# History tiles turned by VectorE in 32x32 blocks and moved by SyncE's DMA queue, in place of TensorE transposes (a recommender kernel with attention)

## The chip, the cores and the metric

One core of one Trainium2 chip. The metric is the device time of one execution in microseconds (us), the median of several runs. Profiles are of single executions, with times from the start of the span, which runs from the first to the last instruction of the program.

## The reference, cut to what matters

512 rows, each with a history of 200 items and a 0/1 mask. An item is a row of 128 numbers: 64 from `mat_table`, 64 from `cat_table` (1000 rows). A small network scores each item of the history against the row's own item; the scores, through a softmax, weigh the items into one vector for each row. A batch-normed network on top gives two outputs for each row.

```
cur  = concat(mat_table[mid], cat_table[cat])                      # 512 x 128
hist = concat(mat_table[historical_mid], cat_table[historical_cat])  # 512 x 200 x 128
comb = concat(cur, hist, cur - hist, cur * hist)
h = sigmoid(comb @ lau_w1 + lau_b1)      # 256
h = sigmoid(h @ lau_w2 + lau_b2)         # 128
aw = (h @ lau_w3 + lau_b3)
scores = softmax(where(mask == 1, aw, NEG)) * mask
lau = sum(scores * hist);  hmean = sum(mask * hist) / sum(mask)
x = bn(concat(u, cur, lau, hmean)) ... three layers with batch norm and leaky relu
```

The products are in float32, and everything behind `comb` is done for masked-in items alone.

## The kernel before, in words

At the start the rows are sorted by the count of their items, and the items that the mask keeps are packed to the front. Then the kernel runs over 32 *units* of 16 rows. A unit has 13 tiles of 128 items by 128 numbers; it is cut into four *quarters* of 4, 3, 3 and 3 tiles (`SORTED.tiles`), in each of which the four rows of a quarter stand side by side in groups of 32 partitions. There are 128 quarters in all. A tile holds items on the partitions: partition 32 g + s, tile u is item 32 u + s of group g's row.

Each engine runs the same list of *ticks* (`walk`), one for each quarter t and `LAG` more behind the last; in tick t it does one stage for quarter t, another for quarter t - 1, and so on (`t.ago(k)`). The code of the program is written out for all 128 quarters. A second plan (`GENERAL`) is for inputs that do not fit the first; it is not taken here. The order of the work on an engine is the order of the code in its `tick`; engines meet at semaphores.

For a quarter q:
- GpSimd (`gather_loop`, L506) gathers the rows of a tile from `mat_table`, and from `cat_table` for part of the tiles, one indirect DMA for each tile and table, into `hist` (ring of four units). A slot is free when its unit is pooled (L511).
- For the other tiles of a quarter (one or two, `products()`) the table row of the category is made by TensorE: SyncE loads the category ids of the items into `cat_rows` on all partitions (`spread_loop`, L422, load at L429, eight loads ahead), VectorE compares them with 1000 ids (`one_hot`, L1188), and TensorE multiplies that with three bfloat16 parts of `cat_table` into the bank `ps_hist` (L699); VectorE adds the three parts into `hist` (L1164, `cats_taken`).
- One tick later TensorE turns the tiles with an identity matrix into the same bank `ps_hist` (L668), after `gathered` and `cats_taken`, and ScalarE copies them to `hist_t` with the items grouped by row (L898, `hist_taken`). `hist_t` has room for two units. TensorE's next products into `ps_hist` wait for `hist_taken` (L696).
- Two ticks later TensorE does the first layer (L642) with weights `w_row` that VectorE makes for each row (L1217); ScalarE applies tanh (L887). Three ticks later come the second layer (L686) and its tanh (L907), four ticks later the scores (L654). Softmax (ticks 7 and 8) and pooling (L677, tick 8) are done once a unit.

The lines around the transposes, as they stand before:

```
wait(pe, gathered[z.slot][z.a], z.arrived())
wait(pe, cats_taken, z.q + 1)
for k, u in enumerate(plan.tiles[z.a]):
    last = pe.transpose(ps_hist[:, k * P:(k + 1) * P], hist[:, z.slot, u, :], ident[:, :])
last.then_inc(hist_flipped, 1)
```

When the last quarter is scored and pooled, the network on top runs (L606, L827, L839), and SyncE stores 512 x 2 results (L496).

Of the kernel before, what the change touches and what calls it, by code (L numbers as in the profile page):

```python
# [28 lines left out]
LAG = 6  # L29
# [76 lines left out]
def rec_kernel(nc, r_uid, r_mid, r_cat, r_historical_mid, r_historical_cat, r_mask, user_table,  # L106
# [10 lines left out]
    with ctx:  # L117
# [8 lines left out]
        def sem(name):  # L126
            return ctx.enter_context(nc.semaphore(name))
# [212 lines left out]
        hist_flipped = sem("hist_flipped")  # L340
        hist_taken = sem("hist_taken")
# [36 lines left out]
        LOADED_MLP = 16 * 15  # L378
        CONSTS = 7
# [42 lines left out]
        def spread_loop(sp, plan):  # L422
            per_unit = plan.tiles[3].stop

            def tick(t):
                count = t.products()
                wait(sp, one_hot_ready, t.q - LOADS + 1)
                tiles = cat_slots[plan.halves][bass.ds(t.n * per_unit + (plan.tiles[t.a].stop - count), count), :]
                sp.dma_start(cat_rows[:, t.load, 0:count * P],  # L429
                             tiles.rearrange("(a t) s -> a (t s)", a=1).broadcast_to([KP, count * P]))\  # L430
                  .then_inc(cats_loaded[t.load], 16)

            def store(turn, first, last):
                sp.wait_ge(small_ready, turn + 1)
                for g in range(G):
                    rows = cat_slots[1].rearrange("(s k) (g c) -> s k g c", s=S, g=G)[first:last, :, g, :]
                    sp.dma_start(rows, cat_small[W * g + first:W * g + last, turn, 0:per_unit * W].rearrange(
                        "s (k c) -> s k c", c=W)).then_inc(cat_stored, 16)
                sp.wait_ge(cat_stored, 16 * G * (turn + 1))

            if plan.halves == 1:
                store(0, 0, SINCE[1])
            else:
# [7 lines left out]
            for t in range(4 * SINCE[1] if plan.halves == 1 else 4 * plan.peel):  # L451
                tick(At(plan, 0, t))
            if plan.halves == 1:
                store(1, SINCE[1], S)
                for t in range(4 * SINCE[1], 4 * S):
                    tick(At(plan, 0, t))
                return
            with sp.Fori(4 * plan.peel // BODY, 4 * plan.units // BODY) as i:
                for j in range(BODY):
                    tick(At(plan, i, j))  # L460
# [165 lines left out]
        def tensor_loop(pe, plan):  # L626
# [4 lines left out]
            def tick(t):  # L631
                z = t.ago(2)
                if z.within:

                    wait(pe, hist_taken, z.q + 1)
                    wait(pe, w_row_ready, z.q + 1)
                    for m in range(M1):
                        wait(pe, t1_ready, M1 * (z.q - 1) + m + 1)
                        at = 0
                        for g in range(G):  # L640
                            first, width = plan.windows[z.a][g]
                            last = pe.matmul(ps_z1[0][m][:, at:at + width], w_row[:, z.two, g, m * P:(m + 1) * P],  # L642
                                             hist_t[:, z.pair, g, first:first + width], start=True, stop=True)
                            at += width
                        last.then_inc(z1_done, 1)
                z = t.ago(4)
# [12 lines left out]
                if isinstance(t.q, int) and t.q == quarters + 3:  # L659

                    mlp1(pe, 0, (1,))
                    mlp1(pe, 1, (0,))
                z = t.ago(1)
                if z.within:
# [5 lines left out]
                z = t.ago(8)  # L670
# [9 lines left out]
                z = t.ago(3)  # L680
# [8 lines left out]
                z = t.ago(9)  # L689
# [14 lines left out]
                if isinstance(t.q, int) and t.q == quarters + 2:  # L704
# [154 lines left out]
        def scalar_loop(act, plan):  # L859
            per_unit = plan.tiles[3].stop  # L860
            hist_t = hist_pair(plan)
# [12 lines left out]
            def tick(t):  # L874
                if isinstance(t.q, int) and t.q == 5:
                    std(act, 0, 2, 1)
                z = t.ago(2)
# [14 lines left out]
                z = t.ago(1)  # L892
                if z.within:

                    wait(act, hist_flipped, z.q + 1)
                    wait(act, z1_done, M1 * (z.q - z.a - 4 * (plan.pairs - 1)))
                    tiles = plan.tiles[z.a]
# [4 lines left out]
                z = t.ago(3)  # L902
# [6 lines left out]
                z = t.ago(7)  # L909
# [5 lines left out]
                z = t.ago(8)  # L915
                if z.a == 0 and z.within:
# [3 lines left out]
                    after = t.ago(8 - 4 * plan.ring)  # L920
# [230 lines left out]
        def vector_loop(dve, plan):  # L1151
# [5 lines left out]
            def tick(t):  # L1157
                z = t.ago(1)
                if z.within:

                    count, last = z.products(), plan.tiles[z.a].stop
                    wait(dve, cats_done, z.q + 1)
                    wait(dve, pooled, z.n - plan.ring + 1)
                    dve.tensor_reduce(hist[:, z.slot, last - count:last, E:D],  # L1164
                                      ps_hist[:, 0:count * 3 * E].rearrange("p (u a e) -> p u e a", a=3, e=E),
                                      AX.X, ALU.add).then_inc(cats_taken, 1)
                z = t.ago(8)
                if z.a == 0 and z.within:
# [13 lines left out]
                    dve.transpose(weights[:, 0:width], exps[:, 0:width]).then_inc(weights_ready, 1)  # L1182
                if t.within:
# [14 lines left out]
                z = t.ago(7)  # L1198
# [12 lines left out]
                z = t.ago(1)  # L1211
# [9 lines left out]
                z = t.ago(9)  # L1221
# [213 lines left out]
```

## Time and profile before

| | us |
|---|---|
| runs | 841.10, 845.92, 837.96; median 841.1 |
| profiled execution | 844.41, span 842.6 |
| PE busy in the span | 791.6 (94%) |
| DVE / ACT / POOL busy | 638.9 / 443.6 / 588.4 |

PE is TensorE, DVE is VectorE, ACT is ScalarE, POOL is GpSimd, SP is SyncE. The busy time of PE is modelled, since matmuls are pipelined, so a PE at 100% may still hold short waits. POOL's busy time leaves out the step between two gathers, which the profile calls "issue". A letter q behind an engine's name (SPq) means its queue of DMAs.

### The profile page before, as it was taken

What the parts mean: (1) busy time and instruction counts of PE and PEld (TensorE: products, weight loads), DVE (VectorE), ACT (ScalarE), POOL (GpSimd) and SP (SyncE); (2) the same over time, 40 slices, a digit from 0 to 9 for tenths busy, and PEclk for the clock granted to TensorE, in tenths of its full rate; (3) what the DMA queues carried; (4) which work ended last, traced back from release to release, by engine and by line L of the source; (5) the groups of instructions that cost most, each with busy time, mean ns of one, the idle gap of its engine ahead of it and who ended that gap; (6) DMA issues with size and microseconds to landing.
All of it is one profiled execution on the core that took longest, in us unless ns stands there. A gap on an engine that the chain in (4) does not pass through costs nothing.

```text
span 842.6 us, 20609 instructions
## 1 busy us (share of the span) xinstructions
PE 791.6 (94%) x7279; PEld 621.5 (74%) x7279; DVE 638.9 (76%) x2192; ACT 443.6 (53%) x1461; POOL 588.4 (70%) x667
## 2 busy tenths in 40 slices
PE   3569999999999999999999999999999999999995
PEld 2247777778878887888788788788878887777632
DVE  8579999866777777777877777787777777777435
ACT  4117555544555555555555655556555556665512
POOL 7377777777777777777777777777777777777200
PEclk9979999999999999999999999999999999999968
DMA  7132232433422333333333343333333222222100
GB/s 172 24 58 35 34 38 35 39 34 41 40 41 36 40 40 39 39 39 40 39 39 40 41 37 40 41 36 40 39 40 38 36 37 38 37 30 28 11 1 1
DMA packets 45867, 32.63 MB, mean 39 GB/s; under 512 B 19109, under 2 KB 35389, under 8 KB 45757
## 3 DMA queue, kind: packets, MB, share of 16 engines
q0 software_dynamic: 19072, 19.57, 24.4%
q1 hardware_dynamic: 26541, 11.25, 5.5%
q8 instruction: 61, 1.00, 0.5%
q14 instruction: 49, 0.40, 0.2%
q10 hardware_dynamic: 144, 0.41, 0.1%
HBM read 31.07 MB, written 0.11 MB: 37 GB/s over the span
## 4 chain that ended last, share of the span: by engine, by line
POOL 68%; issue 22%; PE 7%; DVE 1%; DMA 1%; ACT 0%; POOLq 0%; DVEq 0%
POOL hist L503 66%; PE ps_z L606 2%; PE ps_z L686 1%; POOL own_tok L503 1%; PE ps_hist L777 1%; PE ps_z L642 1%; DMA own_tok<-in_L_rec_cat_table,own_idx 1%; PE ps_z L618 0%; DMA hist<-in_L_rec_mat_table,idx_ring 0%; PE ps_z L827 0%; DVE t L1377 0%; PE ps_hist L699 0%; PE ps_pool L677 0%; DVE bn_raw L1040 0%; PE ps_z L782 0%
## 5 line engine op out<-in xcount | busy, mean ns | idle before, releaser
L503 POOL DMA_INDIRECT hist<-in_L_rec_mat_table,idx_ring x416 | 401.9, 966 | 138.9 <-issue 126.5
L887 ACT ACTIVATE t<-ps_z,z_bias 128x102 f32<-128x102 f32 (+12 forms) x1024 | 257.5, 363 | 193.2 <-PE ps_z L642 193.2
L642 PE MATMUL ps_z<-hist_t,w_row 128*128 128x102 f32 (+12 forms) x2048 | 250.7, 276 | 1.4 <-issue 1.3
L642 PEld LDWEIGHTS ps_z<-hist_t,w_row 128*128 128x128 f32 x2048 | 238.8, 192 | 2.9 <-issue 2.5
L1188 DVE TENSOR_SCALAR one_hot<-cat_rows,cat_id 125x256 bf16<-125x256 f16 (+1 forms) x1024 | 214.2, 298 | 4.7 <-DMA cat_rows<-cat_slots 4.7
L1217 DVE SCALAR_TENSOR_TENSOR w_row<-w_raw,cur_t,ps_z 128x256 f32<-128x256 f32 x512 | 210.7, 471 | 0.0
L699 PEld LDWEIGHTS ps_hist<-cat_part,one_hot 125*128 125x128 bf16 x1984 | 169.0, 99 | 51.8 <-issue 47.3
L686 PE MATMUL ps_z<-t,w_sb 128*128 128x403 f32 (+3 forms) x512 | 204.6, 523 | 0.0
L503 POOL DMA_INDIRECT hist<-in_L_rec_cat_table,idx_ring x168 | 164.9, 982 | 51.2 <-issue 51.2
L699 PE MATMUL ps_hist<-cat_part,one_hot 125*128 125x192 bf16 x1984 | 186.1, 247 | 10.6 <-DVE one_hot L1188 7.5
L1164 DVE TENSOR_REDUCE hist<-ps_hist 128x128 f32<-128x384 f32 (+1 forms) x128 | 69.7, 544 | 115.6 <-PE ps_hist L699 114.5
L907 ACT ACTIVATE t<-ps_z,z_bias 128x462 f32<-128x462 f32 (+3 forms) x128 | 77.9, 609 | 125.9 <-PE ps_z L686 125.9
L686 PEld LDWEIGHTS ps_z<-t,w_sb 128*128 128x128 f32 x512 | 87.6, 191 | 47.7 <-issue 30.2
L898 ACT ACTIVATE hist_t<-ps_hist 128x384 f32<-128x384 f32 (+1 forms) x128 | 72.4, 566 | 16.7 <-PE ps_hist L668 16.7
L668 PE MATMUL ps_hist<-ident,hist 128*128 128x128 f32 x416 | 73.3, 289 | 3.0 <-DMA hist<-in_L_rec_mat_table,idx_ring 2.4
L668 PEld LDWEIGHTS ps_hist<-ident,hist 128*128 128x128 f32 x416 | 43.2, 141 | 24.0 <-issue 16.9
L654 PE MATMUL ps_soft<-t,w_alt 128*32 128x102 f32 (+12 forms) x1024 | 49.7, 265 | 0.5 <-ACT t L907 0.5
L677 PE MATMUL ps_pool<-hist,weights 128*32 128x128 f32 x832 | 34.3, 278 | 5.9 <-DVE weights L1182 5.9
L677 PEld LDWEIGHTS ps_pool<-hist,weights 128*32 128x32 f32 x832 | 25.5, 109 | 12.2 <-issue 10.9
L654 PEld LDWEIGHTS ps_soft<-t,w_alt 128*32 128x32 f32 x1024 | 20.2, 108 | 14.1 <-ACT t L907 1.4
L1207 DVE CUSTOM_DVE_ANT_0 neg_scores<-ps_soft,mask_term 128x416 f32<-128x416 f32 x32 | 18.9, 591 | 14.2 <-PE ps_soft L654 7.1
L1228 DVE COPY pooled_t<-ps_pool 128x16 f32<-128x16 f32 x64 | 8.5, 181 | 26.2 <-PE ps_pool L693 26.2
(173 smaller groups left out, 374.4 us busy)
## 6 DMA issues: line engine op xcount, KB each, us to landing
cat_rows<-cat_slots SPq DMA_DIRECT2D x120, 62.5 KB
hist<-in_L_rec_mat_table,idx_ring POOLq DMA_INDIRECT x416, 3.3
hist<-in_L_rec_cat_table,idx_ring POOLq DMA_INDIRECT x168, 2.7
mw<-in_L_rec_mlp_w SPq DMA_DIRECT2D x1, 768.0 KB
w_raw<-in_L_rec_lau_w SPq DMA_DIRECT2D x1, 512.0 KB, 5.4
mw<-in_L_rec_mlp_w SPq DMA_DIRECT2D x1, 512.0 KB
tok_raw<-in_r_mask ACTq DMA_DIRECT2D x1, 400.0 KB, 3.3
tok_raw<-in_r_historical_mid SPq DMA_DIRECT2D x1, 400.0 KB, 4.1
```

What stands on the lines that cost most here:

```text
L503: pool.indirect_dma_start(dst, None, table[:, :], bass.IndirectOffsetOnAxis(idx, axis=0)).then_inc(done, 16)
L642: last = pe.matmul(ps_z1[0][m][:, at:at + width], w_row[:, z.two, g, m * P:(m + 1) * P], hist_t[:, z.pair, g, first:first + width], start= ...
L654: last = pe.matmul(ps_soft[W * g:W * (g + 1), first:first + width], w3_alt[:, :, :].rearrange("p i x -> p (i x)"), t2[:, z.two, at:at + wi ...
L668: last = pe.transpose(ps_hist[:, k * P:(k + 1) * P], hist[:, z.slot, u, :], ident[:, :])
L686: last = pe.matmul(ps_z2[:, 0:total], w2_sb[:, m, :], t1[:, z.two, m, 0:total], start=(m == 0), stop=(m == M1 - 1))
L699: last = pe.matmul(ps_hist[:, u * 3 * E:(u + 1) * 3 * E], one_hot[:, t.two, chunk, u * P:(u + 1) * P], cat_part[:, chunk, :, :].rearrange( ...
L887: last = act.activation(t1[:, z.two, m, at:at + width], ps_z1[0][m][:, at:at + width], ACT.Tanh, scale=0.5, bias=z1_bias[:, m, bass.ds(z.r ...
L898: act.activation(hist_t[:, z.pair, :, W * tiles.start:W * tiles.stop].rearrange("p g (u c) -> p u g c", c=W), ps_hist[:, 0:P * len(tiles)] ...
L907: act.activation(t2[:, z.two, 0:total], ps_z2[:, 0:total], ACT.Tanh, bias=z2_bias[:, :], scale=0.25).then_inc(t2_ready, 1)
L1164: dve.tensor_reduce(hist[:, z.slot, last - count:last, E:D], ps_hist[:, 0:count * 3 * E].rearrange("p (u a e) -> p u e a", a=3, e=E), AX.X ...
L1188: last = dve.tensor_scalar(one_hot[:, t.two, chunk, 0:count * P], cat_rows[:, t.load, 0:count * P], cat_id[0:KP, chunk:chunk + 1], None, A ...
L1217: last = dve.scalar_tensor_tensor(out=w_row[:, z.two, g, :], in0=w_prod, scalar=cur_t[:, bass.ds(z.row(g), 1)], in1=ps_base[:, 0:H1], op0= ...
```

## The change

TensorE's transposes and ScalarE's copies are gone. VectorE, right behind its reduction, turns every tile of the quarter in blocks of 32x32 (`dve.transpose`, 128 partitions at once) into a buffer `blocks`: `x0` and `own_tok` in turn, two tensors that are free at that time. In a block the items are then along the free dimension, but all four groups' and all four parts of the 128 numbers stand on the wrong partitions. SyncE moves them: for each part j of the 128 numbers and each group g one DMA takes 32 partitions (32 g on) to 32 partitions of `hist_t` (32 j on), 16 a quarter. TensorE's first layer waits for the 16 DMAs by `hist_moved[a]` (one semaphore for each quarter of a unit) and runs a tick later than before; every later stage moves a tick too (`LAG` 7 for 6). VectorE waits, before it fills a buffer, for the moves out of it two quarters earlier. The stage for softmax's end stands ahead of the reduction on VectorE; on TensorE the scores stand ahead of the first layer. SyncE's second store of `cat_small` stands earlier in its queue.

```diff
-LAG = 6
+LAG = 7
...
+        MOVES = 16 * G * (D // W)
...
+        def blocks(plan, t):
+
+            home = x0[:, 3, P if plan.halves == 1 else 0:] if t.two else own_tok[:, :, :].rearrange("p c d -> p (c d)")
+            return home[:, 0:P * len(plan.tiles[t.a])]
...
+            def move(t):
+
+                tiles, size = plan.tiles[t.a], W * len(plan.tiles[t.a])
+                wait(sp, blocks_ready, t.q + 1)
+                sp.nop(nofuse=True)
+                wait(sp, z1_done, M1 * (t.q - t.a - 4 * (plan.pairs - 1)))
+                sp.nop(nofuse=True)
+                for j in range(D // W):
+                    for g in range(G):
+                        sp.dma_start(hist_t[W * j:W * (j + 1), t.pair, g, W * tiles.start:W * tiles.stop],
+                                     blocks(plan, t)[W * g:W * (g + 1), size * j:size * (j + 1)])\
+                          .then_inc(hist_moved[t.a], 16)
...
+            for t in range(4 * plan.peel):
+                if plan.halves == 1 and t == SPREAD[1] + 2 + LOADS:
+                    store(1, SINCE[1], S)
+                if plan.halves == 1 and t == 4 * SINCE[1]:
+                    sp.wait_ge(cat_stored, 16 * G * 2)
+                if t >= LOADS:
+                    move(At(plan, 0, t - LOADS))
                 tick(At(plan, 0, t))
...
+            for t in range(quarters - LOADS, quarters):
+                move(At(plan, 0, t))
...
-                z = t.ago(2)
+                z = t.ago(3)
                 if z.within:
-                    wait(pe, hist_taken, z.q + 1)
+                    wait(pe, hist_moved[z.a], MOVES * (z.n + 1))
                     wait(pe, w_row_ready, z.q + 1)
...
-                z = t.ago(1)
-                if z.within:
-                    wait(pe, gathered[z.slot][z.a], z.arrived())
-                    wait(pe, cats_taken, z.q + 1)
-                    for k, u in enumerate(plan.tiles[z.a]):
-                        last = pe.transpose(ps_hist[:, k * P:(k + 1) * P], hist[:, z.slot, u, :], ident[:, :])
-                    last.then_inc(hist_flipped, 1)
...
                     wait(pe, one_hot_ready, t.q + 1)
-                    wait(pe, hist_taken, t.q)
+                    wait(pe, cats_taken, t.q)
...
-                    act.activation(hist_t[:, z.pair, :, W * tiles.start:W * tiles.stop].rearrange(
-                        "p g (u c) -> p u g c", c=W),
-                        ps_hist[:, 0:P * len(tiles)].rearrange("p (u g c) -> p u g c", g=G, c=W),
-                        ACT.Copy).then_inc(hist_taken, 1)
...
+                    tiles = plan.tiles[z.a]
+                    wait(dve, gathered[z.slot][z.a], z.arrived())
+                    wait(dve, hist_moved[(z.a - 2) % 4], MOVES * (z.ago(2).n + 1))
+                    wait(dve, cats_taken, z.q + 1)
+                    dve.nop(nofuse=True)
+                    dve.transpose(blocks(plan, z).rearrange("p (j u c) -> p u j c", j=D // W, c=W),
+                                  hist[:, z.slot, tiles.start:tiles.stop, :].rearrange("p u (j c) -> p u j c", c=W))\
+                       .then_inc(blocks_ready, 1)
```

SyncE's order before, in the middle of the program: after four stores of category ids (`cat_slots`), one load of `cat_rows` for each quarter, each behind the one-hot step that frees its buffer.

```order
L437 DMA cat_slots<-cat_small 104x1x32 x4
L429 DMA cat_rows<-cat_slots 125x256 x32
L437 DMA cat_slots<-cat_small 312x1x32 x4
L429 DMA cat_rows<-cat_slots 125x256 x80
L429 DMA cat_rows<-cat_slots 125x128 x2
L429 DMA cat_rows<-cat_slots 125x256 x2
```

SyncE's order now, at the second four stores and for the quarters behind them (`own_tok` and `x`, that is `x0`, are the two block buffers; 32x96 is three tiles, 32x128 four).

```order
L457 DMA cat_slots<-cat_small 312x1x32 [waits small_ready]
L457 DMA cat_slots<-cat_small 312x1x32 x3
L449 DMA hist_t<-own_tok 32x96 [waits blocks_ready,z1_done]
L449 DMA hist_t<-own_tok 32x96 x15
L436 DMA cat_rows<-cat_slots 125x256 [waits one_hot_ready]
L449 DMA hist_t<-x 32x96 [waits blocks_ready,z1_done]
L449 DMA hist_t<-x 32x96 x15
L436 DMA cat_rows<-cat_slots 125x256 [waits one_hot_ready]
```

Between two loads of `cat_rows` there now stand 16 moves, the first of them behind VectorE's transpose.

TensorE's order before, one tick: first layer, scores, transposes, second layer, products.

```order
L642 MATMUL ps_z_0_1<-hist_t,w_row 128x91 [waits t1_ready]
L642 MATMUL ps_z_0_1<-hist_t,w_row 128x95
L642 MATMUL ps_z_0_1<-hist_t,w_row 128x96 x2
L654 MATMUL ps_soft<-t,w_alt 32x102 [waits t2_ready]
L654 MATMUL ps_soft<-t,w_alt 32x106 x2
L654 MATMUL ps_soft<-t,w_alt 32x107
L668 MATMUL ps_hist<-ident,hist 128x128 [waits cats_taken,gathered3_2]
L668 MATMUL ps_hist<-ident,hist 128x128 x2
L686 MATMUL ps_z<-t,w_sb 128x462 [waits t2_ready,t1_ready]
L686 MATMUL ps_z<-t,w_sb 128x462
L699 MATMUL ps_hist<-cat_part,one_hot 128x192 [waits hist_taken,one_hot_ready]
L699 MATMUL ps_hist<-cat_part,one_hot 128x192 x15
```

TensorE's order now, one tick: scores, first layer, second layer, products.

```order
L666 MATMUL ps_soft<-t,w_alt 32x96 x2
L681 MATMUL ps_z_0_0<-hist_t,w_row 128x102 [waits t1_ready,w_row_ready,hist_moved3]
L681 MATMUL ps_z_0_0<-hist_t,w_row 128x106 x2
L681 MATMUL ps_z_0_0<-hist_t,w_row 128x107
L681 MATMUL ps_z_0_1<-hist_t,w_row 128x102 [waits t1_ready]
L681 MATMUL ps_z_0_1<-hist_t,w_row 128x106 x2
L681 MATMUL ps_z_0_1<-hist_t,w_row 128x107
L705 MATMUL ps_z<-t,w_sb 128x403 [waits t2_ready,t1_ready]
L705 MATMUL ps_z<-t,w_sb 128x403
L712 MATMUL ps_pool<-stack,pooled_rows 128x32 [waits rows_ready]
L718 MATMUL ps_hist<-cat_part,one_hot 128x192 [waits cats_taken,one_hot_ready]
L718 MATMUL ps_hist<-cat_part,one_hot 128x192 x15
```

The transposes into `ps_hist` are gone from between scores and second layer, the first layer waits for a DMA semaphore, and the products wait for VectorE's reduction rather than for ScalarE's copy.

## Rows read from the trace of the kernel before

**Rows 1.** The page, chain that ended last, by engine.

```profile
POOL 68%; issue 22%; PE 7%; DVE 1%; DMA 1%; ACT 0%; POOLq 0%; DVEq 0%
```

**Rows 2.** Waits of POOL: us in total, times, longest us.

```profile
POOL hist L503 <- issue: 177.7, 583, 0.3
```

**Rows 3.** Busy time by stretch, an early one and one unit in the middle.

```profile
core 0: us, PE busy (x) PEld busy (x) DVE busy (x) ACT busy (x) POOL busy (x), PEclk, DMA share, GB/s
60.00:100.00 40.00, 35.51 (x319) 28.36 (x320) 39.06 (x116) 24.14 (x74) 31.16 (x30) 1.00 0.27 35
...
400.00:422.70 22.70, 22.70 (x220) 18.46 (x219) 17.59 (x62) 13.03 (x44) 17.21 (x19) 1.00 0.30 38
```

**Rows 4.** Timeline at the end: POOL's last gather, PE's last transposes.

```profile
784.34 0.94 POOL L503 DMA_INDIRECT hist<-in_L_rec_mat_table,idx_ring  x1 [0.30 <-issue]
...
788.41 0.55 PE L668 MATMUL ps_hist<-ident,hist 128*128 128x128 f32 x3
```

**Rows 5.** DMA issues: count, KB each, median us to landing.

```profile
hist<-in_L_rec_mat_table,idx_ring POOLq DMA_INDIRECT x416, 3.3
...
out<-in_order SPq DMA_DIRECT2D x1, 4.0 KB, 1.4
```

**Rows 6.** Waits of SP's DMA queue: us in total, times, longest us.

```profile
SPq L429 <- DVE one_hot L1188: 640.4, 117, 9.5
```

**Rows 7.** Groups by line: busy us, mean ns of one, idle before.

```profile
L1164 DVE TENSOR_REDUCE hist<-ps_hist 128x128 f32<-128x384 f32 (+1 forms) x128 | 69.7, 544 | 115.6 <-PE ps_hist L699 114.5
...
L898 ACT ACTIVATE hist_t<-ps_hist 128x384 f32<-128x384 f32 (+1 forms) x128 | 72.4, 566 | 16.7 <-PE ps_hist L668 16.7
L668 PE MATMUL ps_hist<-ident,hist 128*128 128x128 f32 x416 | 73.3, 289 | 3.0 <-DMA hist<-in_L_rec_mat_table,idx_ring 2.4
...
L1182 DVE STREAM_TRANSPOSE weights<-exps 128x416 f32<-128x416 f32 x32 | 19.6, 611 | 3.4
```

**Rows 8.** Timeline of SP's queue, the first loads: start us, us.

```profile
0.76 0.41 SPq L465 DMA_DIRECT2D own_raw<-in_r_uid  x1
1.22 0.44 SPq L465 DMA_DIRECT2D own_raw<-in_r_mid  x1
1.70 0.43 SPq L465 DMA_DIRECT2D own_raw<-in_r_cat  x1
2.17 0.43 SPq L467 DMA_DIRECT2D tok_raw<-in_r_historical_mid  x1
```

**Rows 9.** The same queue, two loads of 64 partitions.

```profile
6.54 0.57 SPq L476 DMA_DIRECT2D bn<-in_L_rec_bn_g  x1
...
13.80 0.48 SPq L482 DMA_DIRECT2D mw<-in_L_rec_mlp_w  x1
```

**Rows 10.** The same queue: eight first loads of cat_rows, four stores, the result.

```profile
41.72 3.54 SPq L429 DMA_DIRECT2D cat_rows<-cat_slots  x8
...
194.20 3.26 SPq L437 DMA_DIRECT2D cat_slots<-cat_small  x4
...
840.74 0.38 SPq L496 DMA_DIRECT2D out<-in_order  x1
```

**Rows 11.** The load of cat_rows by its line: ns min/median/max, first and last start.

```profile
L429 SPq DMA_DIRECT2D cat_rows<-cat_slots x128: 249/250/722, 41.7 to 739.6; - x128
```

**Rows 12.** Timeline of PE: the first transposes, the last first layer.

```profile
54.38 0.66 PE L668 MATMUL ps_hist<-ident,hist 128*128 128x128 f32 x4
...
791.25 1.93 PE L642 MATMUL ps_z<-hist_t,w_row 128*128 128x102 f32 x16
```

**Rows 13.** Busy time by stretch near the end, columns as in rows 3.

```profile
800.00:805.00 5.00, 3.26 (x32) 2.02 (x32) 1.69 (x6) 1.93 (x4) 0.00 (x0) 0.84 0.00 0
805.00:810.00 5.00, 5.00 (x6) 1.00 (x4) 3.28 (x11) 0.57 (x2) 0.00 (x0) 0.50 0.00 0
820.00:825.00 5.00, 3.20 (x8) 1.24 (x7) 4.22 (x22) 2.04 (x4) 0.00 (x0) 1.00 0.00 0
```

More of the change, by code:

```diff
@@ L339, in rec_kernel @@
         cats_taken = sem("cats_taken")
-        hist_flipped = sem("hist_flipped")
-        hist_taken = sem("hist_taken")
+        blocks_ready = sem("blocks_ready")
+        hist_moved = [sem(f"hist_moved{a}") for a in range(4)]
         w_row_ready = sem("w_row_ready")
@@ L423, in spread_loop @@
             per_unit = plan.tiles[3].stop
+            hist_t = hist_pair(plan)
             def tick(t):
@@ L450, in spread_loop @@
                 sp.wait_ge(cat_stored, 16 * G * 2)
-            for t in range(4 * SINCE[1] if plan.halves == 1 else 4 * plan.peel):
-                tick(At(plan, 0, t))
[L453 to L460, printed above, removed]
+            quarters = 4 * plan.units
+            for t in range(4 * plan.peel):
[5 more added lines that the diff above has]
+                    move(At(plan, 0, t - LOADS))
+                tick(At(plan, 0, t))
+            if plan.peel < plan.units:
+                with sp.Fori(4 * plan.peel // BODY, quarters // BODY) as i:
+                    for j in range(BODY):
+                        move(At(plan, i, j).ago(LOADS))
+                        tick(At(plan, i, j))
+            for t in range(quarters - LOADS, quarters):
+                move(At(plan, 0, t))
         @block.sync
@@ L631, in tick @@
             def tick(t):
-                z = t.ago(2)
-                if z.within:
-                    wait(pe, hist_taken, z.q + 1)
[L636 to L646, printed above, removed]
+                z = t.ago(5)
                 if z.within:
@@ L658, in tick @@
                     last.then_inc(scores_done, 1)
-                if isinstance(t.q, int) and t.q == quarters + 3:
+                z = t.ago(3)
+                if z.within:
+                    wait(pe, hist_moved[z.a], MOVES * (z.n + 1))
+                    wait(pe, w_row_ready, z.q + 1)
+                    for m in range(M1):
+                        wait(pe, t1_ready, M1 * (z.q - 1) + m + 1)
+                        at = 0
+                        for g in range(G):
+                            first, width = plan.windows[z.a][g]
+                            last = pe.matmul(ps_z1[0][m][:, at:at + width], w_row[:, z.two, g, m * P:(m + 1) * P],
+                                             hist_t[:, z.pair, g, first:first + width], start=True, stop=True)
+                            at += width
+                        last.then_inc(z1_done, 1)
+                if isinstance(t.q, int) and t.q == quarters + 4:
                     mlp1(pe, 0, (1,))
                     mlp1(pe, 1, (0,))
-                z = t.ago(1)
-                if z.within:
-                    wait(pe, gathered[z.slot][z.a], z.arrived())
-                    wait(pe, cats_taken, z.q + 1)
-                    for k, u in enumerate(plan.tiles[z.a]):
-                        last = pe.transpose(ps_hist[:, k * P:(k + 1) * P], hist[:, z.slot, u, :], ident[:, :])
-                    last.then_inc(hist_flipped, 1)
-                z = t.ago(8)
+                z = t.ago(9)
                 if z.a == 0 and z.within:
@@ L703, in tick @@
                     last.then_inc(cats_done, 1)
-                if isinstance(t.q, int) and t.q == quarters + 2:
+                if isinstance(t.q, int) and t.q == quarters + 3:
                     pe.wait_ge(x0_ready, 2)
@@ L891, in tick @@
                         last.then_inc(t1_ready, 1)
[L892 to L897, printed above, removed]
[L898 to L902 removed]
+                z = t.ago(4)
                 if z.within:
@@ L1157, in tick @@
             def tick(t):
[L1158 to L1167, printed above, removed]
+                z = t.ago(9)
                 if z.a == 0 and z.within:
@@ L1182, in tick @@
                     dve.transpose(weights[:, 0:width], exps[:, 0:width]).then_inc(weights_ready, 1)
+                z = t.ago(1)
+                if z.within:
+                    count, last = z.products(), plan.tiles[z.a].stop
+                    wait(dve, cats_done, z.q + 1)
+                    wait(dve, pooled, z.n - plan.ring + 1)
+                    dve.tensor_reduce(hist[:, z.slot, last - count:last, E:D],
+                                      ps_hist[:, 0:count * 3 * E].rearrange("p (u a e) -> p u e a", a=3, e=E),
+                                      AX.X, ALU.add).then_inc(cats_taken, 1)
+                    tiles = plan.tiles[z.a]
[6 more added lines that the diff above has]
+                       .then_inc(blocks_ready, 1)
                 if t.within:
```

21 lines of the change are left out of this document (10 added, 11 removed).

## The prediction

> **What bounds the kernel now.** I read the chain of waits first, then POOL's waits, then the middle of the kernel cut out as one unit, then SP's own queue. The chain that ended last is almost all GpSimd: 68% of the span is its gathers, and 22% is "issue", the step from one gather to the next [rows 1]. POOL's waits say the same: 583 pauses of at most 0.3 us, and none of them for another engine [rows 2]. So the gathers run without a stop, and nothing that makes the other engines faster can make them end sooner. TensorE is as full: in one unit of four quarters (400 to 422.7 us) PE is busy for all 22.70 us, VectorE for 17.59 [rows 3]. A quarter thus takes 22.70 / 4 = 5.68 us, and two engines need all of it. At the end they meet: the last gather is issued at 784.34 us and the last tiles are transposed at 788.41 [rows 4]; with a landing of 3.3 us [rows 5] they were there at about 787.6, 0.8 us before. SP has nothing to do: its queue waits 640.4 us for the one-hot step that frees the next buffer [rows 6].
>
> **The change, part by part.**
>
> *Removed.* 416 PE transposes, 73.3 us, and 128 ACT copies, 72.4 us [rows 7]. A unit loses 73.3 / 32 = 2.3 us of PE. As POOL goes on at its own pace, this can at best be returned in the few microseconds behind the last gather; I cost it at nothing.
>
> *Added on VectorE.* One block transpose a quarter. The same instruction on 416 columns takes 0.611 us [rows 7], so 384 columns cost 0.56 and 512 cost 0.75, about 2.4 us a unit. VectorE had 22.70 - 17.59 = 5.1 us free there, which hides it. Early it is not free (39.06 of 40 us busy between 60 and 100 us [rows 3]), and there 0.6 us a quarter would show if nothing slower stood beside it; the next term does.
>
> *Added on SyncE.* 16 transfers a quarter, 128 x 16 = 2048 in all, each with 32 partitions of one run (384 or 512 bytes), all in SP's one queue, with the load of cat_rows behind each set of 16. What does one cost the queue? No row has exactly this form, so I bound it.
> - Loads of 128 partitions with one run each, issued one behind the other, start at 0.76, 1.22, 1.70, 2.17 us [rows 8]: (2.17 - 0.76) / 3 = 0.47 us from one to the next, 0.43 to 0.44 of it the instruction.
> - Half the partitions are no cheaper: two loads of 64 partitions took 0.57 and 0.48 us [rows 9]; with 0.045 us between them that is 0.57 on average, the dear end.
> - The store of the result, alone, took 0.38 us [rows 10]; with 0.045 us, 0.425.
> - The one cheaper kind is cat_rows (125 partitions): 0.25 us alone [rows 11], 0.295 with the step, and 3.54 / 8 = 0.44 us when eight follow one another [rows 10]. 0.295 is the cheap end.
>
> I take 0.47: it is the row for transfers that follow each other without a pause, one run to a partition, which these do. A quarter then needs 16 x 0.47 = 7.5 us for the moves, 0.44 for the load, and about 0.18 (an estimate, four steps of 0.045 us between instructions) for two waits and two empty instructions: 8.1 us, against the 5.68 us that a quarter takes now. SyncE becomes the bound.
>
> The Trainium skill ("DMA: Bandwidth & Descriptors", section "Why a DMA increments its semaphore by 16 and not by 1") gives a reason to put 125 partitions aside: a transfer is split over the largest number of DMA engines, at most 16, that divides its slowest dimension, 5 for 125 and 16 for 32, 64 or 128. By that rule the moves cost what the 128-partition loads cost, 0.47; by the cheap row they would cost 0.295 and the result would be the first rival's. The trace sides with the rule, as 0.25 stands only beside 125 partitions.
>
> *Does anything starve SP, or come later still?* A set of blocks may be written when the set before last has landed (two buffers), a landing being 1.4 to 3.3 us [rows 5]. SP is then still issuing the next set, for 8.1 us, and VectorE needs 0.6 us: SP does not wait for it. PE needs the moved tiles two ticks after the tick whose products went into them, 2 x 8.1 us, and reduction (0.54 [rows 7]), transpose, issue and landing need some 0.6 + 0.7 + 7.5 + 2 = 10.8. So SP runs through, and PE waits for hist_moved at the first-layer matmuls of every quarter. Queued behind that wait are PE's second layer and products, and through them VectorE and ACT; all of these have 2.5 us to spare a quarter. Loads of cat_rows sit behind a set of moves, but are issued seven ticks ahead, which hides it. The DMA engines move 208 KB more a quarter; their mean busy share is 0.30 [rows 3].
>
> *Moved.* The first layer comes a tick later and everything behind it too; one tick is added to the pipeline's end, not to each quarter. It is already in the sum, which follows the last quarter's first layer.
>
> *The sum*, against the profiled execution (844.4 us, span 842.6):
> - the first tiles are there at 54.4 us, when PE transposes them now [rows 12]; with a block transpose of 0.75 the first move starts at 55.1
> - 2048 x 0.47 = 962.6
> - 120 loads of cat_rows in between x 0.44 = 52.8
> - the second four stores of cat_small, 3.3 [rows 10]
> - waits, 128 x 0.18 = 23.0
> - landing of the last set, 2.0 (between 1.4 and 3.3)
> - from the last first layer at 791.25 us [rows 12] to the end of the span, 51.4, as the ticks behind it hold the same work
>
> 55.1 + 962.6 + 52.8 + 3.3 + 23.0 + 2.0 + 51.4 = 1150.2; with 1.8 us outside the span, 1152 us. The median of the runs before, 841.1, is 3.3 us below the profiled execution; the pace of SP's queue should not differ between runs, so I make no correction. By the single store's price, 0.425, and 0.295 a load, the same sum is 55.1 + 870.4 + 35.4 + 3.3 + 23.0 + 2.0 + 51.4 + 1.8 = 1042; by the dear end, 0.57, it is 1357.
>
> **The rivals.**
>
> *The queue keeps up (not slower).* If a transfer costs under (5.68 - 0.3 - 0.18) / 16 = 0.32 us, POOL bounds again. For it: 0.25 us for a lone cat_rows load [rows 11]. Against it: every transfer of 128 or 64 partitions costs 0.38 or more. Then the last tiles land at 787.6, the block transpose ends at 788.3, 16 x 0.295 = 4.7 us of issue and 2.0 of landing make 795.0, against 791.25 for the last first layer now: 844.4 + 3.8 = 848 us, no change. Issuing from several engines saves only issue time, says the Trainium skill ("DMA: Bandwidth & Descriptors", section "Issuing engines are not separate DMA queues"), and calls that time usually small beside the transfer; by that, this rival holds. In the trace one issue is indeed short (0.43 us) beside one landing (1.4 to 3.3), but landings overlap and issues of one queue do not.
>
> *Transfers are dearer.* At the 64-partition price, 0.57, the time is 1357 us. For it: those are the narrowest transfers in the trace. Against it: 128 partitions cost less than 64 there, so a narrow transfer is not dear as such.
>
> *TensorE's clock falls.* PE would have about 5.68 - 0.57 = 5.1 us of work in 8.1, so it pauses 3 us in every quarter. The granted clock fell to its lower level (0.50 of full, 1.2 GHz) after 800 to 805 us, with PE busy for 3.26 of 5, but stayed at 2.4 GHz at 820 to 825 us with 3.20 of 5 [rows 13]; so it may fall here. In a quarter of 8.1 us with y us at the lower level PE does 8.1 - y / 2 of work; that falls below 5.1 only when y exceeds 6.0. Until then SP's pace hides it. With y near 8.1 PE would set the pace at 10.2 us, and the sum is 128 x (10.2 - 8.1) = 269 us higher, 1421. A PE that never pauses holds 2.4 GHz in the unit of [rows 3], so that end is unlikely.
>
> **How the numbers follow.** SP bound at 0.42 to 0.5 us a transfer: 0.74, with its middle at 1152. Dearer transfers: 0.12. Clock: 0.05. The queue keeps up: 0.06, of which 0.02 ends over 1% faster and 0.04 within 1%. Between keeping up and 0.42 us: 0.03, slower. A measurement of this kernel tells about 1% from no change. That gives faster 0.02, same 0.04, slower 0.94. The range goes from just under the single-store sum, 1030, part of the way to the dear end, 1290 (0.53 us a transfer).
>
> **What would show it.** Right: 2048 moves on SP's queue about 0.47 us apart with hardly a wait among them; PE's waits for the DMA that writes hist_t some 2 to 3 us at nearly every first layer; ticks of 8.1 us; POOL waiting for "pooled" and idle in between; ACT's copy gone; VectorE's transposes at 0.56 and 0.75. Wrong: moves under 0.32 us apart or SP waiting for blocks_ready (then another engine bounds); a granted clock near 0.5 with PE never idle; landings so long that VectorE waits for hist_moved.

## The result and the profile after

| | median us | runs | lowest to highest |
|---|---|---|---|
| before | 839.8 | 4 | 838.0 to 845.9 |
| after | 1514.0 | 4 | 1513.6 to 1517.3 |

The ratio is 1.80, with a 95% interval of 1.792 to 1.809. The prediction had the direction and the place, but its time, 1152 us, is 362 us too low, and 1514 is above the range (1030 to 1290). The profiled execution of after took 1513.6 us, its span 1511.8.

The page of after: busy time by engine, and the chain that ended last, by engine.

```profile
PE 980.6 (65%) x6863; PEld 757.1 (50%) x6863; DVE 711.1 (47%) x2320; ACT 403.5 (27%) x1333; POOL 582.5 (39%) x667
...
SPq 86%; issue 8%; PE 3%; POOL 1%; DVE 1%; DMA 1%; ACT 0%; DVEq 0%; POOLq 0%
```

The chain that was 68% gathers [rows 1] is now 86% SP's queue. No engine is busy for more than 65% of the span.

Waits of after: the engine that waits, for whom, us in total, times, longest.

```profile
POOL hist L529 <- ACT idx_ring L888: 596.5, 28, 26.0
PE ps_z L681 <- DMA hist_t<-x: 251.6, 64, 6.2
PE ps_z L681 <- DMA hist_t<-own_tok: 235.9, 64, 7.1
DVE x L1196 <- DMA hist_t<-x: 233.1, 63, 5.9
DVE own_tok L1196 <- DMA hist_t<-own_tok: 171.6, 58, 6.9
POOL hist L529 <- issue: 171.5, 555, 2.3
...
SPq L444 <- DVE own_tok L1196: 6.3, 1, 6.3
```

Read it from the bottom. SP waits for `blocks_ready` once, 6.3 us, and never again. Everybody else waits for SP: PE at each of the 128 first layers, 487.5 us in all; VectorE for room in its two block buffers; POOL, which before had waited for another engine only once (12.4 us, ahead of its first gather into `hist`), now 596.5 us. The line names `idx_ring`: ScalarE writes the next indices there behind the pooling that frees the slot of `hist`, and that pooling comes late.

SP's queue in after, the moves and the loads of `cat_rows` by line: ns min/median/max, first and last start in us.

```profile
L449 SPq DMA_DIRECT2D hist_t<-own_tok x1024: 507/591/1952, 52.2 to 1451.5; - x171
L449 SPq DMA_DIRECT2D hist_t<-x x1024: 507/591/1678, 63.9 to 1462.3; - x171
L436 SPq DMA_DIRECT2D cat_rows<-cat_slots x128: 303/474/1280, 41.7 to 1378.6; - x128
```

A move is 0.591 us where the prediction had 0.43 (0.47 with the step), and a load of `cat_rows` is 0.474 where it was 0.250 [rows 11].

The timeline of the same queue over two quarters: start, us, what.

```profile
806.78 0.50 SPq L436 DMA_DIRECT2D cat_rows<-cat_slots  x1
807.43 10.02 SPq L449 DMA_DIRECT2D hist_t<-own_tok  x16
817.50 0.47 SPq L436 DMA_DIRECT2D cat_rows<-cat_slots  x1
818.12 10.69 SPq L449 DMA_DIRECT2D hist_t<-x  x16
828.85 0.47 SPq L436 DMA_DIRECT2D cat_rows<-cat_slots  x1
```

There is no gap beyond 0.15 us for the two waits: the queue issues from one end to the other. A quarter takes 818.12 - 807.43 = 10.7 us here and 1410.7 / 128 = 11.0 on average (from the first move to the end of the last), forecast 8.1. From one move to the next it is 10.02 / 16 = 0.63 us: 0.591 and a step of 0.04. The second set has a longer issue in it (10.69).

PE's timeline in the first of these quarters, with the idle time before in brackets, and the same stretch by engine busy time (columns as in rows 3).

```profile
808.28 3.75 PE L681 MATMUL ps_z<-hist_t,w_row 128*128 128x102 f32 x16 [4.12 <-DMA hist_t<-x]
```

```profile
800.00:811.00 11.00, 6.88 (x59) 5.62 (x51) 3.55 (x13) 1.94 (x9) 5.26 (x6) 0.81 0.21 39
```

PE stands still for 4 us, then does its first layer in 3.75 us, against 1.93 before [rows 12]: the granted clock is 0.81 over this stretch, where it was 1.00 in the unit of [rows 3]. So PE goes in part at its lower level, 1.2 GHz. It costs nothing: PE is through in 6.9 of 11 us, and SP sets the pace. The DMA engines are less busy than before, a share of 0.21 against 0.30 [rows 3].

### The profile page after: what moved, and what is told of

It reads as the page before. It is cut to its first block, busy times and chain, and to the rows that moved or that the text cites. A ratio compares the mean times of both kernels' runs of the same rounds, so it can differ in the third digit from the quotient of the medians.

```text
span 1511.8 us, 22077 instructions
## 1 busy us (share of the span) xinstructions
PE 980.6 (65%) x6863; PEld 757.1 (50%) x6863; DVE 711.1 (47%) x2320; ACT 403.5 (27%) x1333; POOL 582.5 (39%) x667
## 4 chain that ended last, share of the span: by engine, by line
SPq 86%; issue 8%; PE 3%; POOL 1%; DVE 1%; DMA 1%; ACT 0%; DVEq 0%; POOLq 0%
SPq L449 82%; SPq L436 4%; PE ps_z L632 1%; POOL own_tok L529 0%; PE ps_hist L796 0%; DMA hist<-in_L_rec_mat_table,idx_ring 0%; POOL hist L529 0%; PE ps_z L705 0%; DMA own_tok<-in_L_rec_cat_table,own_idx 0%; PE ps_z L681 0%; SPq L457 0%; PE ps_z L846 0%; DVE t L1393 0%; SPq L444 0%; SPq L446 0%
## 5 line engine op out<-in xcount | busy, mean ns | idle before, releaser
L681 PE MATMUL ps_z<-hist_t,w_row 128*128 128x102 f32 (+12 forms) x2048 | 402.6, 377 | 487.5 <-DMA hist_t<-x 251.6
L529 POOL DMA_INDIRECT hist<-in_L_rec_mat_table,idx_ring x416 | 400.6, 963 | 716.7 <-ACT idx_ring L888 596.5
L681 PEld LDWEIGHTS ps_z<-hist_t,w_row 128*128 128x128 f32 x2048 | 372.2, 281 | 517.2 <-DMA hist_t<-x 266.0
L905 ACT ACTIVATE t<-ps_z,z_bias 128x102 f32<-128x102 f32 (+12 forms) x1024 | 269.2, 352 | 868.2 <-PE ps_z L681 818.4
L705 PE MATMUL ps_z<-t,w_sb 128*128 128x403 f32 (+3 forms) x512 | 274.1, 669 | 0.0
L705 PEld LDWEIGHTS ps_z<-t,w_sb 128*128 128x128 f32 x512 | 122.4, 266 | 75.6 <-issue 65.9
L1196 DVE STREAM_TRANSPOSE x<-hist 128x384 f32<-128x384 f32 x64 | 37.0, 578 | 233.1 <-DMA hist_t<-x 233.1
L1196 DVE STREAM_TRANSPOSE own_tok<-hist 128x512 f32<-128x512 f32 x64 | 41.3, 645 | 173.6 <-DMA hist_t<-own_tok 171.6
L696 PE MATMUL ps_pool<-hist,weights 128*32 128x128 f32 x832 | 52.6, 379 | 1.4 <-DVE weights L1181 1.4
L696 PEld LDWEIGHTS ps_pool<-hist,weights 128*32 128x32 f32 x832 | 38.1, 151 | 10.0 <-issue 6.8
L1170 DVE TENSOR_SCALAR safe_sum<-exp_sum,edge_col 128x1 f32<-128x1 f32 x32 | 6.8, 214 | 59.2 <-ACT exps L921 57.9
```

What stands on the lines that cost most here:

```text
L529: pool.indirect_dma_start(dst, None, table[:, :], bass.IndirectOffsetOnAxis(idx, axis=0)).then_inc(done, 16)
L696: last = pe.matmul(pool_rows[W * q:W * (q + 1), :], weights[:, u * W:(u + 1) * W], hist[:, z.slot, u, :], start=(u < 4), stop=(u >= last_t ...
L705: last = pe.matmul(ps_z2[:, 0:total], w2_sb[:, m, :], t1[:, z.two, m, 0:total], start=(m == 0), stop=(m == M1 - 1))
L905: last = act.activation(t1[:, z.two, m, at:at + width], ps_z1[0][m][:, at:at + width], ACT.Tanh, scale=0.5, bias=z1_bias[:, m, bass.ds(z.r ...
L1196: dve.transpose(blocks(plan, z).rearrange("p (j u c) -> p u j c", j=D // W, c=W), hist[:, z.slot, tiles.start:tiles.stop, :].rearrange("p ...
```

## The experiments

The theory after the result: a move costs SP more because both of its ends are in SBUF, the core's own memory, which no transfer of before has. Rivals: it is dear because it has only 32 partitions, or because it changes partitions; any transfer is dear when many follow each other; the DMA engines or whatever serves all queues are the limit; or the price is as forecast and something else holds SP up.

**1. issue_price.** The kernel before, in which SP is idle [rows 6], issues eight more transfers of one form behind each of the quarters 48 to 73, thirteen forms, two quarters each. `own_tok` and `w_cur` lie in SBUF, `mlp_w1` (printed as in_L_rec_mlp_w) and `probe_out` in DRAM.

```diff
                     tick(At(plan, 0, t))
+                    if 48 <= t < 48 + 2 * 13:
+                        probe((t - 48) // 2, t - 48)
...
+                    if form == 0:
+                        last = sp.dma_start(to[0:32, 0:96], w_cur[32:64, 0:96])
...
+                    if form == 2:
+                        last = sp.dma_start(to[0:128, 0:96], w_cur[0:128, 0:96])
...
+                    if form == 8:
+                        last = sp.dma_start(to[0:32, 0:96], mlp_w1[0:32, 0:96])
...
+                    if form == 11:
+                        last = sp.dma_start(out_[0:32, 0:96], w_cur[0:32, 0:96])
```

> The kernel before, with 8 extra transfers on SP's otherwise idle queue in each of quarters 48 to 73, two quarters for each of 13 forms; nothing reads what they write. Theory A (a transfer that reads SBUF is what is dear): out of SBUF about 0.59 us whatever the partition count (16, 32, 64, 128), from DRAM about 0.43 at 32 and 128 partitions. Theory B (few partitions are dear): 32 partitions 0.59 from DRAM too, 128 partitions 0.43 from SBUF too. Theory C (any transfer behind another in a running kernel is dear): all forms that use 16 DMA engines near 0.59. In all three 125 partitions are cheaper (0.25 to 0.35). The total time stays within 1% of before, as SP has 5 us to spare a quarter.

The run took 835.6 us beside 837.3. SP's queue by line, seven of the forms: SBUF to SBUF with 32 partitions to other partitions and to the same ones, then with 128, 125 and 4, then DRAM to SBUF with 32 and SBUF to DRAM with 32.

```profile
L447 SPq DMA_DIRECT2D own_tok<-w_cur x8: 507/592/1289, 292.2 to 304.1; - x8
L449 SPq DMA_DIRECT2D own_tok<-w_cur x8: 508/590/948, 309.5 to 320.2; - x8
L451 SPq DMA_DIRECT2D own_tok<-w_cur x8: 464/601/1399, 324.6 to 334.8; - x8
L457 SPq DMA_DIRECT2D own_tok<-w_cur x8: 684/692/822, 368.9 to 381.6; - x8
L459 SPq DMA_DIRECT2D own_tok<-w_cur x8: 577/580/629, 386.8 to 396.4; - x8
L463 SPq DMA_DIRECT2D own_tok<-in_L_rec_mlp_w x8: 310/421/423, 416.8 to 424.5; - x8
L469 SPq DMA_DIRECT2D probe_out<-w_cur x16: 302/422/1374, 457.1 to 466.5; - x16
```

Within SBUF an issue takes 0.58 to 0.60 us for 4, 32 or 128 partitions (0.69 for 125), and 0.591 with runs of 64 bytes instead of 384; whether the partitions change makes no difference (0.592 and 0.590). With one end in DRAM the same 32 partitions take 0.42. So neither the number of partitions nor that of bytes makes the difference of these two prices, and following each other does not either: both kinds did. My theory had blamed the read from SBUF; that fell too, since SBUF to DRAM is cheap.

The Trainium skill ("DMA: Bandwidth & Descriptors", section "Why a DMA increments its semaphore by 16 and not by 1") has a rule for the number of DMA engines, by which 125 partitions run on 5 and 32 or 128 on 16; I had used it to put the cheap row aside. Loads from DRAM bear that use out (125 partitions 0.34 us, 128 partitions 0.43), but within SBUF 125 were the dearest, so fewer engines do not mean a cheaper issue.

**2. issue_price_2.** The same arrangement with DRAM on both ends, with SBUF copies and DRAM loads in turn, and with each kind issued alone, after the transfer before it has landed.

```diff
+                    if form == 0:
+                        last = sp.dma_start(out_[0:32, 0:96], mlp_w1[0:32, 0:96])
...
+                    if form == 4:
+                        wait(sp, probed, 16 * (8 * n + i))
+                        last = sp.dma_start(to[0:32, 0:96], w_cur[32:64, 0:96])
```

> The kernel before with 8 extra transfers in every third of the quarters 48 to 87 and more, two sets for each of 7 forms. Theory A (both ends in SBUF is the dear form, wherever it stands in the queue): alone, with the one before landed, SBUF to SBUF 0.50 to 0.55 us, DRAM to SBUF and SBUF to DRAM 0.30 to 0.35; DRAM to DRAM like one end, 0.42; in sets that alternate, each form keeps its own price. Theory B (an SBUF to SBUF transfer holds up the one behind it): alone all forms near 0.32, and in alternating sets the DRAM load behind it is the dear one.

SP's queue by line: DRAM to DRAM; in turn, an SBUF copy behind a DRAM load and a DRAM load behind an SBUF copy; then alone SBUF to SBUF, DRAM to SBUF, SBUF to DRAM.

```profile
L447 SPq DMA_DIRECT2D probe_out<-in_L_rec_mlp_w x16: 495/592/1289, 294.1 to 314.1; - x16
...
L452 SPq DMA_DIRECT2D own_tok<-w_cur x8: 513/513/567, 362.6 to 414.7; - x8
L454 SPq DMA_DIRECT2D own_tok<-in_L_rec_mlp_w x8: 321/580/585, 362.2 to 415.2; - x8
L457 SPq DMA_DIRECT2D own_tok<-w_cur x8: 507/510/513, 430.2 to 461.5; - x8
L460 SPq DMA_DIRECT2D own_tok<-in_L_rec_mlp_w x8: 311/316/321, 470.5 to 502.2; - x8
L463 SPq DMA_DIRECT2D probe_out<-w_cur x16: 302/302/308, 509.5 to 548.8; - x16
```

DRAM to DRAM is as dear as SBUF to SBUF, which I had not expected. Two ends of one kind are dear, one end of each is cheap: 0.59 against 0.42 behind a transfer of its own kind, and within SBUF 0.51 against 0.31 alone (DRAM to DRAM was not run alone). When the two kinds alternate they do not keep their prices, though theory A said that they would: a load right behind an SBUF copy pays 0.58, and the copy right behind a load 0.51, as if alone. So the price hangs on the transfer ahead as well. This fits `cat_rows`, unchanged itself, which went from 0.250 to 0.474 behind the moves; the next experiment shows it behind loads from DRAM.

**3. from_dram.** The kernel after, with nothing changed but the place that the 16 moves read from. They read rows of `mlp_w1` in DRAM, in the same sizes and to the same places, so the regrouping of the tiles is left out.

```diff
-                                     blocks(plan, t)[W * g:W * (g + 1), size * j:size * (j + 1)])\
+                                     mlp_w1[W * g:W * (g + 1), size * j:size * (j + 1)])\
```

> All 16 transfers a quarter stand where they stand in the changed kernel, with their waits, sizes and destinations; only the source is other data, in DRAM (rows of mlp_w1 in place of the blocks), so that the regrouping is left out and the output is not the reference's. Theory (the price of an issue with both ends in SBUF is the whole miss of the prediction): 0.465 us from one to the next, 16 x 0.465 + 0.45 + 0.1 + 0.27 for the longer ones = 8.3 us a quarter, 52 + 128 x 8.3 + 49 + 2 = 1160 us, within 30 us. Rival (what made a quarter 11 us is the waits, the landings or the long run of transfers, not their kind): 1450 to 1515 us.

1162.2 us (1161.1 to 1163.7), 1.383 times before (1.373 to 1.392). SP's moves and loads of `cat_rows` by line, and its wait for blocks.

```profile
L449 SPq DMA_DIRECT2D hist_t<-in_L_rec_mlp_w x2048: 310/421/1723, 52.3 to 1108.0; - x187
L436 SPq DMA_DIRECT2D cat_rows<-cat_slots x128: 306/322/1504, 42.1 to 1045.4; - x128
```

```profile
SPq L444 <- DVE own_tok L1196: 6.4, 1, 6.4
```

A quarter takes (1108.0 + 0.4 - 52.3) / 128 = 8.25 us, forecast 8.1, and the load of `cat_rows` is back at 0.322. The count of transfers, their sizes, the waits and the order are those of after; the source alone takes 352 us off, and the prediction's sum comes out within 1%. So all but some 10 of the 362 us of the miss come from the moves having their source in SBUF: their own price, and that of the load behind each set.

**4. two_queues.** The same 16 moves, 11 issued by SP and 5 by ScalarE. If the DMA engines or something that serves all queues set the price, nothing is won.

```diff
+        ON_SP = 11
...
+                moves(sp, plan, t, hist_t, range(0, ON_SP))
...
+                z = t.ago(2)
+                if z.within:
+                    wait(act, blocks_ready, z.q + 1)
...
+                    moves(act, plan, z, hist_t, range(ON_SP, G * (D // W)))
```

> The same 16 moves, 11 issued by SP and 5 by ACT, output whole. Theory (the price is time of the issuing engine's own sequencer): SP 11 x 0.633 + 0.9 = 7.9 us a quarter, ACT 5 x 0.63 + 2.9 = 6.1: 55 + 128 x 7.9 + 55 = 1120 us. Rival (the price is a shared descriptor generator or the DMA engines): the two queues slow each other, near 1500 us.

1123.2 us (1119.7 to 1129.0), ratio 1.342 (1.332 to 1.351). The moves by line: of both queues out of `own_tok`, and SP's out of `x`.

```profile
L403 ACTq DMA_DIRECT2D hist_t<-own_tok x320: 514/612/1637, 54.5 to 1058.9; - x160
L403 SPq DMA_DIRECT2D hist_t<-own_tok x704: 507/591/1857, 51.8 to 1063.2; - x176
L403 SPq DMA_DIRECT2D hist_t<-x x704: 507/591/2002, 59.5 to 1071.1; - x176
```

Beside 5 moves of ACT, SP's median move costs what it cost alone, 0.591, though ACT's issues fell within SP's for 329 of their 402 us; the mean is 0.622 for 0.605, as more of them were long. So 11 / 16 of the moves take (1071.1 + 0.6 - 51.8) / 128 = 8.0 us a quarter (1071.1 us is the start of the last). Nearly all of the price is the issuing queue's own. The Trainium skill ("DMA: Bandwidth & Descriptors", section "Issuing engines are not separate DMA queues") says that several issuers save only the sequencer's time to start a transfer, usually small beside the transfer. Here the trace differs in size: that time was what bounded, and sharing it saved 391 us.

**5. four_wide and eight_half.** How few transfers bring the kernel back, and do their bytes cost anything? four_wide moves the same bytes in 4 transfers of 128 partitions a quarter, eight_half in 8 of 64; both leave the regrouping of partitions out.

```diff
-        MOVES = 16 * G * (D // W)
+        MOVES = 16 * G
...
+                for g in range(G):
+                    sp.dma_start(hist_t[:, t.pair, g, W * tiles.start:W * tiles.stop],
+                                 blocks(plan, t)[:, size * g:size * (g + 1)])\
+                      .then_inc(hist_moved[t.a], 16)
```

> 4 transfers of 128 partitions a quarter instead of 16 of 32: the same bytes, but they are copied without the change of partition, so the regrouping is left out and the output is not the reference's. Theory (the count of issues on SP's queue is the bound): 4 x 0.63 + 0.5 + 0.1 = 3.1 us of SP a quarter, under 5.68, so POOL's gathers bound again: 840 to 855 us, SP waiting for blocks_ready. Rival (bytes, or the landing of the moves, are the bound): still near 1500 us.

> 8 transfers of 64 partitions a quarter, same bytes, regrouping left out, output not the reference's. Theory (count): 8 x 0.633 + 0.5 + 0.1 + 0.2 for the longer ones = 5.9 us a quarter, just over what POOL and PE need: 55 + 128 x 5.9 + 2 + 51 + 2 = 865 us. Rival (bytes): near 1500. If 64 partitions cost 0.43 each: 840 to 855.

four_wide took 848.5 us (844.9 to 850.9), ratio 1.012 (1.005 to 1.019); eight_half 881.6 us (877.1 to 887.1), ratio 1.052 (1.043 to 1.060), more than the 865 expected, in part because SP waited 19.6 us for blocks there behind its first wait (25.9 us in all, 6.3 for the first), which that sum left out. four_wide's chain and SP's wait for blocks:

```profile
POOL 36%; PE 22%; issue 14%; DVE 7%; ACT 0%; DMA 0%; POOLq 0%; DVEq 0%
```

```profile
SPq L444 <- DVE own_tok L1195: 211.1, 63, 6.4
SPq L444 <- DVE x L1195: 118.8, 64, 4.0
```

With the bytes of after but a quarter of the issues SP waits 330 us and POOL leads the chain again. So bytes do not set the 1514 us; nor do they the price of an issue, which is 0.602 here for four times the bytes. And 848.5 is what the rest of the change takes when transport is hidden: block transposes, a tick more, no TensorE transposes. It is 1.2% slower than before, 11.2 us beside the 837.3 measured with it. The removed 146 us of PE and ACT work [rows 7] buy nothing that shows.

**6. via_dram, via_dram_late, via_dram_ahead.** Could cheap transfers make the same regrouping? The blocks go to DRAM in one store, and come back in 4 loads, each with the four groups side by side: 5 mixed transfers instead of 16 within SBUF.

```diff
+                sp.dma_start(there, blocks(plan, t)).then_inc(bounced[t.load], 16)
+                wait(sp, bounced[t.load], 16 * (t.load_turn + 1))
...
+                    sp.dma_start(hist_t[W * j:W * (j + 1), t.pair, :, W * tiles.start:W * tiles.stop],
+                                 there[:, size * j:size * (j + 1)].rearrange("(g f) c -> f g c", g=G))\
```

> The blocks go to DRAM in one store of 128 partitions and come back in four loads of 32 partitions (four runs each), regrouped by the access pattern on the DRAM side; output whole. Theory (an issue costs 0.47 us when one end is in DRAM, 0.63 when both are in SBUF, and only the count and the kind of issues matter): 5 issues x 0.47 + 0.4 for cat_rows + 0.1, and SP waits some 1.5 to 2 us for the store to land: 4.4 to 4.9 us a quarter, under 5.68, so 845 to 860 us. If the four-run loads cost like the 104-run stores (0.76 us): 5.9 us a quarter, 870 us. Rival (what is dear is moving the tiles at all, by bytes or landings, now doubled): over 950.

887.1 us (881.3 to 889.8), ratio 1.052 (1.045 to 1.058), so it missed 845 to 860. SP's loads by line, and its waits for the store to land:

```profile
L454 SPq DMA_DIRECT2D hist_t<-bounce x512: 302/432/1858, 54.9 to 837.2; - x171
```

```profile
SPq L452 <- DMA bounce<-own_tok: 190.7, 63, 6.3
SPq L452 <- DMA bounce<-x: 178.2, 62, 4.3
```

The price was as the theory has it, 0.43. The wait for the landing was not: 368.9 / 125 = 2.95 us, where I had taken 1.5 to 2. It holds SP's queue, and the chain that ended last goes through that landing for 25% of the span; a quarter takes (837.2 + 0.4 - 54.9) / 128 = 6.1 us instead of 5.7. Two tries to do better failed. via_dram_late leaves the landing as it is and lets TensorE make the category rows of two tiles in every quarter of the last four units too, where the kernel has POOL gather one of them in two quarters out of four:

```diff
-              by_product=(2, 2, 2, 2), late=(1, 1, 2, 2), windows=firsts(WIDTHS), peel=S, ring=4, pairs=2)
+              by_product=(2, 2, 2, 2), late=(2, 2, 2, 2), windows=firsts(WIDTHS), peel=S, ring=4, pairs=2)
```

> As via_dram, and in the last four units TensorE makes 8 of the 32 more category tiles (late 2, 2, 2, 2 in place of 1, 1, 2, 2), which takes 8 gathers off GpSimd. Theory (POOL bounds to the end, PE has 2.3 us a unit free): 8 x 1.25 = 10 us less than via_dram, if SP is not the bound there. Rival (the last units are bound by PE, VectorE or SP): no gain or a small loss.

892.1 us, 1.061 (1.055 to 1.067): nothing won. via_dram_ahead stores quarter q first and then fetches q - 1, so that the landing is past:

```diff
                     move(At(plan, 0, t - LOADS))
                 tick(At(plan, 0, t))
+                if t > LOADS:
+                    fetch(At(plan, 0, t - LOADS - 1))
```

> As via_dram, but SP stores the blocks of a quarter and only then fetches those of the quarter before, so it does not stand still for the landing of the store (2.9 us a quarter in via_dram). Theory (SP's queue in order was the bound of via_dram at 5.9 us a quarter): SP needs 5 x 0.47 + 0.4 + 0.2 = 3.0 us, POOL bounds again, 845 to 862 us; the tiles come later to the first layer, which may cost PE a wait of up to 1 us in some quarters. Rival (the round trip through DRAM itself is late, wherever SP waits): no better than 887.

973.8 us, 1.159 (1.150 to 1.167): far worse than the 845 to 862 expected. SP's waits:

```profile
SPq L446 <- DVE own_tok L1209: 281.5, 64, 6.7
SPq L446 <- DVE x L1209: 217.3, 64, 5.3
```

SP now waits 498.8 us for blocks. The fetch of quarter q - 1 stands behind the wait for the blocks of q, and PE's work on q - 1 behind that fetch. The waits fit such a loop through SP, and so does the chain that ended last, in which the landing of fetches takes 27% of the span (4% in via_dram); no run tested it further. No version tried is faster than before.

## Why the prediction was wrong

- **The step that failed** is the price of a move: "I take 0.47: it is the row for transfers that follow each other without a pause, one run to a partition, which these do". They have one run to a partition, but not the same ends. Each row that I bounded with [rows 8 to 11] has one end in DRAM. For such a transfer 0.47 was right within 0.01 (from_dram: 0.421 and the step of 0.04); within SBUF it is 0.63. Even the dear end, 0.57, came from narrow loads, and from 4 to 128 partitions width turned out not to matter, save for 125.
- **The sum, term by term.** From the first move to the end of the last I had 962.6 + 52.8 + 3.3 + 23.0 = 1041.7 us; the trace has 1462.9 - 52.2 = 1410.7, which is +369. Of these 2048 x (0.633 - 0.47) = +334 are the moves, 120 x 0.516 - 52.8 = +9 the loads behind them, and about +26 what is left: some of the issues (59 of the moves) took 0.7 to 1.95 us, in part set off by waits that I had put too high. Start (52.2 for 55.1) and what follows the last move (48.9 for 2.0 + 51.4) give 7.4 back. 1152 + 369 - 7.4 = 1513.6.
- **SyncE becomes the bound, and nothing starves it:** right. One wait of 6.3 us, then issues end to end; from_dram shows the same at the lower price.
- **Landings and VectorE.** VectorE does wait for moves out of its buffers, 404.7 us. I had listed that as a sign against the forecast; it was a bad sign to choose, since SP never waited for the blocks in turn, so those waits cost nothing.
- **PE's waits** were forecast at 2 to 3 us at nearly every first layer; they are 487.5 / 128 = 3.8 at every one, as the quarter is longer.
- **VectorE's transposes** cost nothing, as forecast: one of 384 columns is 0.578 us (forecast 0.56), while SP is the bound. With transport hidden they belong to the 1.2% of four_wide, which I did not split.
- **The rivals.** "The queue keeps up" fell at 16 transfers. That its 848 stands so near the 848.5 of four_wide is luck: it had 3.8 us added to a profiled execution of 844.4, and there were 11.2 on top of 837.3. "Transfers are dearer" had the right term, at 1357, for the wrong reason, as it put the price down to few partitions. The clock's 1421 came nearest as a number, by luck: the clock did fall, to 0.81 in the mean, as that rival said, but it decided nothing, because PE still had 4 us to spare in a quarter.

The DMA engines were never the question: their busy share fell. What bounds is a queue that needs 0.63 us of its own for each instruction, however little this moves.

## What to carry to other kernels

Count the transfers of a queue as instructions: so many issues by the time from one to the next, against the time of the stage. Take that time from a row whose two ends lie where those of the new transfer will lie; a row with one run a partition too, but other ends, was 0.16 us off, times 2048. Look at what stands ahead of it in the queue as well. Where a layout needs many small moves, first cut their number (4 instead of 16 kept the queue off the bound, though without the regrouping) or share them between queues, and only then think of bytes.

## What the runs showed of the hardware

- An issue on SP's queue, of one run a partition, takes 0.58 to 0.60 us back to back where both ends are in SBUF (4 to 128 partitions; 0.69 for 125) or both in DRAM, and 0.42 to 0.43 with one end in each (32 and 128 partitions; 0.34 for a load of 125). Alone it is 0.51 within SBUF and 0.30 to 0.32 with one end in each. A load from DRAM right behind an SBUF copy pays 0.58, and the copy behind the load 0.51. On ScalarE's queue a move within SBUF took 0.61. Why the ends matter stays open.
- One end in each does not make every issue cheap: the stores of `cat_small`, with 13 runs a partition, took 0.66 to 0.88 us in after.
- 59 of the 2048 moves of after took 0.7 to 1.95 us, on average one every 24 us (1410.7 / 59); from_dram has such issues too, up to 1.72 us, and with ScalarE issuing as well they were commoner (117 of SP's 1408 in two_queues). Their cause was not looked for.
- Storing 128 partitions to DRAM and waiting for the landing held SP for 2.95 us a time in via_dram, on average.
